# Two gate-times-up products moved from VectorE to GpSimd, one eviction moved from ScalarE to VectorE, and a new order of all calls

## The edit

For tiles 3 and 5 the first half of the product is made by GpSimd. It can't read the up half from PSUM, so ScalarE first copies it, scaled, to SBUF. VectorE, and no longer ScalarE, evicts tile 3's turned codes. ScalarE, and no longer VectorE, evicts the first transpose of Wkv, the second part of q and the transposed tokens of tile 4. HALVED names the tile whose codes are turned in two jobs, as before the last. Every list of calls is in a new order, the two functions below are called for the first time, and the lists of the feed-forward part are shown.

```diff
-    ('tr', 7, 0), ('tr', 7, 1), ('pv', 7), ('xqT', 2), ('aT', 6), ('xqT', 3), ('op', 5), ('aT', 7), ('op', 6),
-    ('xqT', 4), ('ht', 0, None), ('ht', 1, None), ('dn', 0), ('xqT', 5), ('xqT', 6), ('dn', 1), ('ht', 2, None),
-    ('ht', 3, None), ('dn', 2), ('ht', 4, None), ('dn', 3), ('ht', 5, None), ('dn', 4), ('ht', 6, 0),
+PRODUCER = [('vector', 'vector'), ('vector', 'vector'), ('vector', 'vector'), ('gpsimd', 'vector'), ('vector', 'vector'),
+    ('gpsimd', 'vector'), ('vector', 'vector')]
...
+HALVED = [6]
...
+    ('tr', 5, 1), ('op', 3), ('pv', 5), ('xqT', 0), ('aT', 5), ('tr', 6, 0), ('tr', 6, 1), ('op', 4), ('xqT', 1),
+    ('tr', 7, 0), ('tr', 7, 1), ('pv', 6), ('pv', 7), ('aT', 6), ('aT', 7), ('xqT', 2), ('op', 5), ('xqT', 3),
+    ('xqT', 4), ('op', 6), ('ht', 0, None), ('xqT', 5), ('ht', 1, None), ('dn', 0), ('dn', 1), ('ht', 2, None),
+    ('xqT', 6), ('ht', 3, None), ('dn', 2), ('ht', 4, None), ('dn', 3), ('ht', 5, None), ('dn', 4), ('ht', 6, 0),
     ('ht', 6, 1), ('dn', 5), ('dn', 6)]
...
-        return [("ht", t, 0), ("ht", t, 1)] if t == NT - 1 else [("ht", t, None)]
+        return [("ht", t, 0), ("ht", t, 1)] if t in HALVED else [("ht", t, None)]
...
-            gate_up_scales(3)
+            round_gated(0, 0)
             round_tokens(4)
-            round_gated(0, 0)
             down_scales(0)
+            round_gated(0, 1)
             moments_to_factors(12)
-            round_gated(0, 1)
+            round_gated(1, 1)
+            gate_up_scales(4)
             power(12)
             normalise_second(5)
+            multiply_gated(3, 0)
+            round_tokens(5)
             down_scales(1)
-            round_gated(1, 1)
+            gate_up_scales(5)
             moments_to_factors(13)
             power(13)
+            down_scales(2)
             normalise_second(6)
-            gate_up_scales(4)
-            round_tokens(5)
+            round_gated(3, 0)
+            down_scales(3)
+            round_gated(3, 1)
             round_tokens(6)
-            gate_up_scales(5)
-            down_scales(2)
             add_residual(0)
-            round_gated(3, 0)
-            round_gated(3, 1)
+            multiply_gated(5, 0)
+            down_scales(4)
             gate_up_scales(6)
-            down_scales(3)
             round_gated(4, 0)
             round_gated(4, 1)
-            down_scales(4)
-            add_residual(1)
             round_gated(5, 0)
             round_gated(5, 1)
+            add_residual(1)
             add_residual(2)
             down_scales(5)
             down_scales(6)
...
+            ternary_signs(4)
+            read('aT', 6)
             silu_gate(1, 0)
-            read('aT', 6)
             silu_gate(1, 1)
             read('xqT', 2)
             ternary_signs(5)
             read('aT', 7)
             silu_gate(2, 0)
             read('xqT', 3)
+            silu_gate(2, 1)
             read_sum(5)
-            silu_gate(2, 1)
             round_gated(1, 0)
+            read('xqT', 4)
             silu_gate(3, 0)
-            read('xqT', 4)
             read_sum(6)
+            copy_up(3, 0)
+            silu_gate(3, 1)
             read('ht', 0, None)
-            silu_gate(3, 1)
             silu_gate(4, 0)
+            silu_gate(4, 1)
+            round_gated(2, 0)
+            read('xqT', 5)
             read('ht', 1, None)
-            scale_down_product(0)
-            silu_gate(4, 1)
-            read('xqT', 5)
-            round_gated(2, 0)
             round_gated(2, 1)
             silu_gate(5, 0)
+            scale_down_product(0)
             silu_gate(5, 1)
+            copy_up(5, 0)
             read('xqT', 6)
             read('ht', 2, None)
+            scale_down_product(1)
             silu_gate(6, 0)
             silu_gate(6, 1)
-            scale_down_product(1)
-            read('ht', 3, None)
+            read('ht', 4, None)
             scale_down_product(2)
-            read('ht', 4, None)
+            read('ht', 5, None)
             round_gated(6, 0)
-            read('ht', 5, None)
             read('ht', 6, 0)
             scale_down_product(5)
...
             second_moments(4)
-            token_scales(3)
-            token_maxima(4)
+            token_maxima(3)
             divide_by_sums(6)
             divide_by_sums(7)
+            token_maxima(4)
+            token_scales(3)
             gate_times_up(0, 0)
-            invert_token_scales(3)
             gate_times_up(0, 1)
-            token_scales(4)
             gated_maxima(0)
             gate_times_up(1, 0)
+            token_scales(4)
+            invert_token_scales(3)
             gated_scales(0)
+            invert_token_scales(4)
+            invert_gated_scales(0)
             gate_times_up(1, 1)
             second_stats(5)
-            invert_token_scales(4)
-            invert_gated_scales(0)
             gated_maxima(1)
             second_moments(5)
             gated_scales(1)
+            invert_gated_scales(1)
             gate_times_up(2, 0)
-            invert_gated_scales(1)
             gate_times_up(2, 1)
             second_stats(6)
+            gated_maxima(2)
+            gated_scales(2)
+            token_maxima(5)
             second_moments(6)
-            gated_maxima(2)
-            token_maxima(5)
-            gate_times_up(3, 0)
             token_scales(5)
+            gate_times_up(3, 1)
+            invert_gated_scales(2)
+            invert_token_scales(5)
+            gated_maxima(3)
+            gate_times_up(4, 0)
+            gated_scales(3)
+            gate_times_up(4, 1)
+            invert_gated_scales(3)
             token_maxima(6)
-            gated_scales(2)
-            invert_token_scales(5)
             token_scales(6)
-            gate_times_up(3, 1)
+            gated_maxima(4)
             invert_token_scales(6)
-            invert_gated_scales(2)
-            gate_times_up(4, 0)
-            gated_maxima(3)
-            gate_times_up(4, 1)
-            gated_scales(3)
-            invert_gated_scales(3)
-            gated_maxima(4)
-            gate_times_up(5, 0)
+            gate_times_up(5, 1)
             gated_scales(4)
-            gate_times_up(5, 1)
             invert_gated_scales(4)
+            read('ht', 3, None)
             gated_maxima(5)
+            gated_scales(5)
+            invert_gated_scales(5)
             gate_times_up(6, 0)
-            gated_scales(5)
             gate_times_up(6, 1)
-            invert_gated_scales(5)
             gated_maxima(6)
             gated_scales(6)
             invert_gated_scales(6)
...
             scores(7)
+            job('xqT', 0)
             transpose_attention(5)
             transpose_scores(6)
             output_projection(4)
+            job('xqT', 1)
+            transpose_scores(7)
             products_with_v(6)
-            transpose_scores(7)
+            products_with_v(7)
             gate_up(0, 0)
-            products_with_v(7)
             gate_up(0, 1)
-            job('xqT', 2)
             transpose_attention(6)
             gate_up(1, 0)
+            transpose_attention(7)
             gate_up(1, 1)
+            job('xqT', 2)
+            output_projection(5)
+            gate_up(2, 0)
             job('xqT', 3)
-            output_projection(5)
-            transpose_attention(7)
-            gate_up(2, 0)
             gate_up(2, 1)
+            job('xqT', 4)
             output_projection(6)
             gate_up(3, 0)
-            job('xqT', 4)
+            gate_up(3, 1)
             transpose_gated(0)
-            gate_up(3, 1)
-            transpose_gated(1)
             gate_up(4, 0)
-            down_projection(0)
             gate_up(4, 1)
             job('xqT', 5)
-            job('xqT', 6)
-            down_projection(1)
+            transpose_gated(1)
+            down_projection(0)
             gate_up(5, 0)
             gate_up(5, 1)
+            down_projection(1)
             transpose_gated(2)
+            job('xqT', 6)
             transpose_gated(3)
             gate_up(6, 0)
             gate_up(6, 1)
```

More of the change, by code:

```diff
@@ L35 @@
 FINISHER = ['gpsimd', 'gpsimd', 'gpsimd', 'vector', 'vector', 'gpsimd', 'vector']
-PRODUCER = [('vector', 'vector'), ('vector', 'vector'), ('vector', 'vector'), ('vector', 'vector'), ('vector', 'vector'),
-    ('vector', 'vector'), ('vector', 'vector')]
-JOBS = [('wkvT', 0), ('ctxT', 0), ('wqT', 0), ('k', 0, (0, 1), (0, 1)), ('xT', 0), ('ctxT', 1), ('wkvT', 1),
[10 rows of a table removed]
+PRODUCER = [('vector', 'vector'), ('vector', 'vector'), ('vector', 'vector'), ('gpsimd', 'vector'), ('vector', 'vector'),
+    ('gpsimd', 'vector'), ('vector', 'vector')]
+HALVED = [6]
+JOBS = [('wkvT', 0), ('ctxT', 0), ('wqT', 0), ('xT', 0), ('ctxT', 1), ('wkvT', 1), ('q', 0, 1),
[10 rows of a table added]
     ('ht', 6, 1), ('dn', 5), ('dn', 6)]
@@ L510, in _ @@
             first_power(0)
-            half_identity()
             moments_to_factors(1)
+            moments_to_factors(2)
             power(1)
```

(183 more changed lines are left out.)

## The program it belongs to

```python
# x: (16, 56, 256), ctx: (16, 1500, 64); 16 heads of 16
q = layernorm(x) @ Wq.T
k, v = split(ctx @ Wkv_expand.T, 2)
scores = where(causal, q_h @ k_h.T / sqrt(16), lowest)
x = x + softmax(scores) @ v_h (heads joined) @ Wout.T
# _qlinear(x, w): weights rounded to -1, 0, 1 by w / mean|w|;
#   activations rounded by x / (max|row| / 127 + EPS); the product is rescaled
gate = silu(_qlinear(layernorm(x), w_gate))        # 256 -> 1024
up = _qlinear(layernorm(x), w_up)                  # 256 -> 1024
out = x + _qlinear(gate * up, w_down)              # 1024 -> 256
```

## Baseline

| | |
|---|---|
| median of 3 runs | 84.95 us (84.55, 84.95, 88.42) |
| profiled execution | 84.52 us, of which the span is 82.8 us |
| busy, share of the span | TensorE 76.5 us (92%), VectorE 64.5 us (78%), ScalarE 57.0 us (69%), GpSimd 47.3 us (57%) |
| granted TensorE clock | full (1.00) throughout |
| chain that ended last | TensorE 53%, VectorE 15%, GpSimd 14%, issue 7%, DMA 4%, ScalarE 3% |

### Profiler output for the unedited kernel

One profiled execution on the slowest core, in us unless ns is written; L12 is line 12 of the kernel. 1 busy time (PEld: TensorE's weight loads), 2 busy tenths in 40 slices (PEclk: granted clock), 3 DMA queues, 4 the chain that ended last, 5 costly groups with the idle time before them and its releaser, 6 DMA issues.

```text
span 82.8 us, 2740 instructions
## 1 busy us (share of the span) xinstructions
PE 76.5 (92%) x1035; PEld 56.2 (68%) x1035; DVE 64.5 (78%) x160; ACT 57.0 (69%) x101; POOL 47.3 (57%) x117
## 2 busy tenths in 40 slices
PE   4899999999999999999999899999999889989950
PEld 2177748698889887889787687648565465557730
DVE  3564987896847988999679983699999599999520
ACT  0615386899879992405249695979979599998720
POOL 5650488778994006169980584230689675589230
PEclk9999999999999999999999999999999999999999
DMA  0878799980000019400000093000490002001413
GB/s 18 228 208 288 181 380 355 373 352 28 0 0 8 4 38 126 98 0 4 8 0 8 0 192 61 8 0 0 87 166 0 0 0 67 4 0 63 135 59 127
DMA packets 11748, 7.60 MB, mean 92 GB/s; under 512 B 6552, under 2 KB 11480, under 8 KB 11736
## 3 DMA queue, kind: packets, MB, share of 16 engines
q1 hardware_dynamic: 11068, 6.93, 31.9%
q10 hardware_dynamic: 668, 0.51, 2.2%
HBM read 4.95 MB, written 0.92 MB: 71 GB/s over the span
## 4 chain that ended last, share of the span: by engine, by line
PE 53%; DVE 15%; POOL 14%; issue 7%; DMA 4%; ACT 3%; POOLq 0%; ACTq 0%
PE bank L1049 27%; PE sc L1049 13%; PE bank L1173 6%; DMA wkv_sb<-_L_xattn_Wkv_expand_dram 4%; POOL wf_sb L490 3%; DVE h_sb L881 3%; POOL y_sb L439 3%; POOL rstd L433 3%; DVE shifted L819 3%; PE bank L1116 2%; POOL wf_sb L274 2%; ACT wf_sb L640 2%; PE bank L1194 2%; DVE amax L888 1%; PE bank L1248 1%
## 5 line engine op out<-in xcount | busy, mean ns | idle before, releaser
L1049 PE MATMUL sc<-wT,xqT 128*128 128x512 bf16 x56 | 14.0, 379 | 0.6 <-DVE h_sb L881 0.6
L640 ACT ACTIVATE wf_sb<-sc,s_out 128x512 f32<-128x512 f32 x14 | 9.5, 692 | 2.0 <-POOL s_out L470 1.0
L352 ACT ACTIVATE pT<-bank 128x448 f32<-128x448 f32 x16 | 7.9, 544 | 4.3 <-PE bank L1173 3.9
L881 DVE SCALAR_TENSOR_TENSOR h_sb<-sc,s_out,wf_sb 128x512 f32<-128x512 f32 x14 | 10.3, 742 | 0.0
L426 POOL TENSOR_SCALAR veps<-mv 128x1 f32<-128x1 f32 x13 | 2.5, 192 | 13.4 <-DVE mv L854 9.7
L1049 PEld LDWEIGHTS bank<-v_wide,pT 128*64 128x64 f32 x256 | 8.1, 138 | 2.4 <-issue 2.3
L812 DVE TENSOR_REDUCE mx<-sc 128x16 f32<-128x896 f32 x8 | 8.7, 1088 | 1.0 <-PE sc L1049 1.0
L1049 PE MATMUL bank<-v_wide,pT 128*64 128x34 f32 x256 | 9.0, 225 | 0.1
L1049 PEld LDWEIGHTS sc<-wT,xqT 128*128 128x128 bf16 x56 | 4.9, 97 | 5.8 <-DVE h_sb L881 1.9
L819 DVE TENSOR_TENSOR shifted<-sc,mx 128x896 f32<-128x896 f32 x8 | 8.7, 1087 | 0.1
L1173 PE MATMUL bank<-ident,shifted 128*128 128x128 f32 x64 | 8.5, 276 | 0.0
(11 more groups left out here) (115 smaller groups left out, 160.9 us busy)
## 6 DMA issues: line engine op xcount, KB each, us to landing
wf_sb<-in_L_ffn_w_gate_dram SPq DMA_DIRECT2D x1, 1024.0 KB, 5.5
wf_sb<-in_L_ffn_w_up_dram SPq DMA_DIRECT2D x1, 1024.0 KB, 9.4
wf_sb<-in_L_ffn_w_down_dram SPq DMA_DIRECT2D x1, 1024.0 KB, 11.4
out_dram<-k_wide SPq DMA_DIRECT2D x7, 128.0 KB, 1.8
x_sb<-in_x_dram SPq DMA_DIRECT2D x1, 512.0 KB, 4.3
wq_sb<-in_L_xattn_Wq_dram ACTq DMA_DIRECT2D x1, 256.0 KB, 3.3
x_sb<-in_x_dram SPq DMA_DIRECT2D x1, 256.0 KB, 3.4
wo_sb<-in_L_xattn_Wout_dram SPq DMA_DIRECT2D x1, 256.0 KB, 5.9
```

What stands on the lines that cost most here:

```text
L352: last = nc.scalar.activation(pT[:, i % 2, n0:n0 + 4 * 2 * S].rearrange("p (m b q) -> p m b q", m=4, b=2), bank[:, :].rearrange("p (m b q) ...
L640: nc.scalar.activation(g_sb[:, t % 2, GC * c:GC * c + GC], SC[:, j % 4, :], ACT.Silu, scale=s_out[:, 0, t:t + 1]).then_inc(silu_ready, 1)
L881: nc.vector.scalar_tensor_tensor(h_sb[:, t % 3, cols], SC[:, j % 4, :], s_out[:, 1, t:t + 1], g_sb[:, t % 2, cols], ALU.mult, ALU.mult).th ...
L1049: return nc.tensor.matmul(*a, **k)
```

## Forecast, written ahead of the run

TensorE was taken as busy and unchanged to about 52 us, VectorE as the limit near the end. 0.7 us off VectorE plus 0.8 us of wait filled, less 0.5 us, is 1.0 us: 84.0 us, range 82.3 to 86.0.

## Measured

New time over old: 1.052, so slower.

The changed kernel takes 89.28 us in the median (88.53, 88.83, 89.72 and 91.52 us), against 84.75 us of the kernel before (4 runs, 84.48 to 88.42). The ratio, which leaves out the slowest run of each kernel, is 1.052, with a 95% interval of 1.039 to 1.064. It also began slowly: its first score matmuls start at 12.59 us, those of the kernel before at 10.21 us. So its later times stand about 2 us too late beside those of the other profiles.

The account below looks back on a forecast made before the run.

Parts of the forecast that it names:

- the first 52 us I take as unchanged: Up to about 52 us TensorE is busy nearly all the time and its jobs are only reordered; the widest uncertainty.
- The gain in the feed-forward part: Late stretch where VectorE is the limit: less VectorE work and a filled wait, less GpSimd's delay, 1.0 us.
- 0.7 us off VectorE: Near the end, tile 3's first-half product (0.74 us) leaves VectorE; in the full stretch nothing is won.
- 0.8 us of a wait filled: VectorE's 1.13 us wait before 65.09 us, filled as the sixth and seventh tiles' maxima go behind other work.
- 0.5 us given back: GpSimd's products, estimated at 1.4 us each, come back in part as later tokens and later codes for TensorE.
- The 1.13 us wait for the seventh tile's tokens: VectorE's one wait near the end, before 65.09 us, for normalised tokens; much of it can be filled.
- The strongest way to slower: GpSimd's products delay tiles 3 and 5's maxima and later tokens; wait stays, a second appears: 1.8 us lost, 86.7 us.

## Looking back

### Why the prediction was wrong

The forecast was 84.0 us, with a range of 82.3 to 86.0 us, 0.27 for faster by over 2%, and 0.13 for slower by over 2%. The kernel took 89.28 us, against 84.75 us before.

- **The step that failed: "the first 52 us I take as unchanged".** The reasoning was that TensorE is busy nearly all the time there, and that the change only reorders the same jobs. TensorE's own work is the same, and it stays nearly full up to 53.5 us. But the up weights for the next stage are prepared in that time by GpSimd (two roundings), ScalarE (two signs) and a DMA of 4 to 6 us. The new order put the roundings behind a layernorm factor, and the last signs behind those and a softmax. In the profile of the changed kernel TensorE ran out of work at 53.5 us and waited 3.70 us for the DMA. Counted from the first score matmuls, the signs end at 38.4 us in the four profiles with this order and at 36.4 us in the kernel before, 2.0 us later. The DMA then took 6.0 and not 4.2 us to land, 1.8 us more, and there was only 0.24 us of slack. These late up weights are the main cause. With the two roundings and the last signs alone put earlier in the changed kernel, it took 84.23 us, and the wait was gone. With the last signs alone put 3.3 us later in the kernel before, that one took 90.1 and not 84.74 us.
- **The clock was left out.** Late in the wait or just behind it the granted clock falls to 0.50, and in the profile of the changed kernel the first eight gate and up matmuls take 3.57 us where they take 1.89 us at full clock. With 16 idle matmuls in the wait the clock stayed at 1.00 and the kernel took 87.05 us. So of the 4.5 us lost, the lower clock is 2.2 us (89.28 - 87.05), the late weights are 2.8 us (87.05 - 84.23), and the rest of the change gives 0.5 us back. The part of the clock is no fixed price. Taken from the single runs of 88.53, 88.83 and 89.72 us it is 1.5, 1.8 and 2.7 us; their mean granted clock is 0.98, 0.98 and 0.958. "TensorE: Matmul & The Clock Gate" of the Trainium skill ("Why this matters for your kernels") says that idle gaps between bursts of matmuls drop TensorE to half rate. The rows agree, with 0.50 granted behind the wait.
- **The gain in the feed-forward part: right in kind, too large.** Forecast was 1.0 us: 0.7 us off VectorE, 0.8 us of a wait filled, 0.5 us given back. With the weights early the changed kernel took 84.23 us, and 84.69 us with both products back on VectorE as well: 0.5 us for the products. Their prices were near: 1.26 us on GpSimd (forecast 1.4) and 0.69 us for tile 3's turned codes on VectorE (forecast 0.8). The 1.13 us wait for the seventh tile's tokens did vanish, but it vanished with the products on VectorE too (0.17 us left there). So it was the order, and the forecast's 0.8 us for it came to nothing: the new order with early weights and the products on VectorE stands at 1.001 of the kernel before.
- **The strongest way to slower was the wrong one.** It named GpSimd's products and gave 86.7 us. In the changed kernel a maximum waits 0.34 us for such a product, and with both products back on VectorE the changed kernel stayed as slow, 90.04 us.

### What to carry to other kernels

When all calls are reordered, follow every input of the next stage back to its last maker, and compare when that maker ends and how long its DMA takes with when the main engine arrives; a busy engine's unchanged work says nothing of it. Here one sign call had almost no slack: put 3.3 us later in the kernel before, it made a wait of 3.17 us and cost 5.4 us in all. When TensorE will have to wait (here 3.2 to 3.8 us), count the matmuls behind the wait at half clock too, here 2.2 us on top of 2.8 us. If the wait can't be removed, idle matmuls in it can save that part, as they did in the one kernel where it was tried. Before two profiles are compared by when a row starts, compare where a common early row stands in both.

### What the runs showed that was not expected

- The time from issue to landing of the same turning DMA differs: 6.0 us in the changed kernel, 6.05 us with the down weights' roundings moved, 4.25 us in the kernel before with its signs late. GpSimd's roundings aren't the reason, as moving them left it at 6.05 us. The DMA's own packets show more. Its semaphore rises in 16 steps, and it ends with 32 packets of 4 bytes. In the changed kernel 15 steps come from 55.29 to 55.41 us and the last one at 56.99 us. A packet of 16 KB of the instruction queue starts at 54.99 us, when the data has moved, and takes 0.97 us; the last two 4-byte packets start right behind it, at 55.95 us. The instruction queue in the list of DMA queues, changed kernel (queue, kind: packets, MB, share of 16 engines), has eight such packets:

```profile
q8 instruction: 8, 0.13, 0.6%
```

  Each of the eight profiles has three such DMAs, for the gate, up and down weights, 24 in all. Sixteen times no such packet falls among its own, and it takes 4.23 to 4.36 us; eight times one does, and it takes 5.15 to 6.08 us. For the up weights one does in exactly the four profiles with the late signs in the new order; with the early signs the packet comes just after the landing (51.93 against 51.78 us). So up to 1.8 us of the 3.7 us wait go with an instruction packet that falls there. No run moved that packet alone, what sets its time stays open, and so does why the last step comes 1.0 to 1.1 us behind the last 4-byte packet in those four, and 0.4 to 0.5 us behind it in the other twenty. "DMA: Bandwidth & Descriptors" of the Trainium skill ("Anatomy of one DMA") says of DMAs issued from GpSimd that the semaphore can't fire until the last byte is confirmed to have landed, and that this makes up most of about 2.0 us. This DMA is issued from SyncE, and the time behind its last packet is shorter here, 0.4 to 1.1 us.
- The profiled run of the changed kernel began slowly by chance: its first score matmuls started at 12.59 us, against 10.39 and 10.29 us in two kernels with the same calls up to there. The 16 matmuls that turn the context took 408 ns each and not 272 ns. The trace's first record of the clock, at 1.00, is at 10.40 us in that run and at 4.25 to 6.28 us in the other seven, and ahead of the first record the windows print 1.00 with nothing behind it. So the 1.00 printed there does not show full clock; matmuls at the lower clock up to 10.40 us fit both the later record and the 408 ns. This is no part of the median's loss, and a lone profile could be misread as a loss in the start.
